# Latent query contraction: three full-array matmuls, or twelve in parts of the array with the tokens halved

**Profiler page.** One profiled execution on the slowest core, in us unless ns is written; L12 is line 12 of the kernel. 1 busy time (PEld: TensorE's weight loads), 2 busy tenths in 40 slices (PEclk: granted clock), 3 DMA queues, 4 the chain that ended last, 5 costly groups with the idle time before them and its releaser, 6 DMA issues.

```text
span 930.5 us, 16788 instructions
## 1 busy us (share of the span) xinstructions
PE 885.0 (95%) x5636; PEld 743.0 (80%) x5636; DVE 609.8 (66%) x1621; ACT 480.9 (52%) x1582; POOL 357.0 (38%) x304
## 2 busy tenths in 40 slices
PE   5999999999999999998999987899999999989998
PEld 4899999999999888786666655577777767789997
DVE  6577776777765375532556776766676753488887
ACT  3655655656562022334787782466666664443332
POOL 2243343333330010003456685667776663720000
PEclk9999999999999999999999999999999999989999
DMA  4011010110224103300000000000100110000000
GB/s 133 32 32 63 31 63 31 42 51 31 74 95 143 68 1 135 160 35 1 1 1 2 1 2 1 0 2 1 61 31 1 46 46 1 1 1 13 12 11 11
DMA packets 12277, 34.11 MB, mean 37 GB/s; under 512 B 2680, under 2 KB 7800, under 8 KB 11200
## 3 DMA queue, kind: packets, MB, share of 16 engines
q1 hardware_dynamic: 12224, 33.42, 10.2%
HBM read 32.36 MB, written 1.05 MB: 36 GB/s over the span
## 4 chain that ended last, share of the span: by engine, by line
PE 81%; DVE 8%; ACT 4%; POOL 3%; issue 3%; DMA 0%; SPq 0%; DVEq 0%; POOLq 0%; ACTq 0%
PE bank L1890 14%; PE bank L2407 7%; PE bank L2311 7%; PE bank L2000 5%; PE bank L2346 5%; PE bank L1902 4%; PE bank L2487 3%; PE bank L1938 3%; PE bank L2370 3%; PE bank L2381 3%; PE bank L2391 3%; PE bank L2359 3%; PE bank L1926 3%; PE bank L1913 3%; POOL work L742 2%
## 5 line engine op out<-in xcount | busy, mean ns | idle before, releaser
L690 POOL TENSOR_TENSOR norm<-norm,half 128x8 f32<-128x8 f32 x32 | 52.6, 1643 | 142.4 <-DVE norm L903 142.4
L1890 PE MATMUL bank<-W_hi,H_hi 128*128 128x384 f32 x256 | 94.2, 368 | 0.7 <-DVE H_lo L887 0.7
L780 POOL TENSOR_TENSOR work<-work,l_rc 128x512 f32<-128x512 f32 x64 | 65.3, 1042 | 63.5 <-DVE l_rc L1260 63.5
L1890 PE MATMUL bank<-W_hi,H_lo 128*128 128x384 f32 x256 | 86.9, 339 | 0.0
L1890 PE MATMUL bank<-W_lo,H_hi 128*128 128x384 f32 x256 | 86.8, 339 | 0.0
L1734 ACT ACTIVATE work<-bank,l_nm 128x256 f32<-128x256 f32 x128 | 58.9, 472 | 48.6 <-DVE l_nm L1254 48.2
L742 POOL TENSOR_TENSOR work<-work,a_rc 128x512 f32<-128x512 f32 x64 | 65.3, 1041 | 47.0 <-DVE a_rc L1193 46.7
L1254 DVE TENSOR_REDUCE l_nm<-bank 128x2 f32<-128x512 f32 x64 | 41.2, 686 | 46.7 <-PE bank L2359 46.7
L1487 ACT COPY work<-bank 128x512 f32<-128x512 f32 x64 | 37.5, 587 | 55.2 <-PE bank L1913 55.2
L667 POOL TENSOR_TENSOR ln_r<-ln_var,half 128x2 f32<-128x2 f32 x24 | 16.8, 698 | 125.1 <-DVE ln_var L854 125.1
L1690 ACT ACTIVATE work<-bank,a_nm 128x256 f32<-128x256 f32 x128 | 60.0, 502 | 6.9 <-DVE a_nm L1189 6.6
(11 more groups left out here) (260 smaller groups left out, 2644.2 us busy)
## 6 DMA issues: line engine op xcount, KB each, us to landing
HN<-in_w_head SPq DMA_DIRECT2D x14, 512.0 KB, 3.2
work<-in_qkv_b SPq DMA_DIRECT2D x16, 192.0 KB, 3.5
o_w<-in_o_w SPq DMA_DIRECT2D x1, 2048.0 KB, 10.1
big<-in_wq SPq DMA_DIRECT2D x1, 2048.0 KB, 11.9
o_w<-in_wo_T SPq DMA_DIRECT2D x1, 2048.0 KB, 16.8
big<-in_e_gu SPq DMA_DIRECT2D x1, 2048.0 KB, 7.5
work<-in_wkc SPq DMA_DIRECT2D x1, 1536.0 KB, 7.2
big<-in_qr_T SPq DMA_DIRECT2D x1, 1536.0 KB, 6.6
```

Source lines behind the costliest of these rows:

```text
L690: nc.gpsimd.tensor_tensor(norm[:, 1, a, :], norm[:, 0, a, :], half[:, 0:NT], ALU.pow).then_inc(ss_pow, 1)
L780: nc.gpsimd.tensor_tensor(l_p[:, n], l_p[:, n], l_rc[:, n, :].unsqueeze(2).broadcast_to([P, TB, S]), ALU.mult).then_inc(lp_ok, 1)
L1890: ins = mm(PJ[t % 3][:, 0:3 * D0], x_part[:, k, cols], w_part[:, j, k, 0:3 * D0], start=(k == 0 and m == 0), stop=(k == KT - 1 and m == 2))
```

**Old kernel.**

| what | before |
|---|---|
| median of 3 runs | 934.17 us (933.75 to 935.42) |
| profiled execution | 932.5 us, span 930.5 us |
| granted PE clock, mean | 0.993 of full speed |
| PE busy | 885.0 us (95%) |
| DVE busy | 609.8 us (66%) |
| ACT busy | 480.9 us (52%) |
| POOL busy | 357.0 us (38%) |
| chain that ended last | PE 81%, DVE 8%, ACT 4%, POOL 3%, issue 3% |

**Computes.**

```python
q_r = jnp.einsum('bshq,hqr->bhsr', q_big, W_qr)   # q_big: queries after w_kc_q and rope, 192 numbers a head
k_r = jnp.einsum('bld,hdr->bhlr', kv_r, W_kr)
scores = jnp.einsum('bhsr,bhlr->bhsl', q_r, k_r)
attn = jax.nn.softmax(scores, axis=-1)
ctx_c = jnp.einsum('bhsl,bld->bhsd', attn, kv_r)
```

**Patch.** The rows of Gw and of the query tiles are laid out anew: in the first two of the three tiles rows 0 to 63 belong to the first head and rows 64 to 127 to the second, while the third keeps its order. For the first two tiles PE then runs four 64x64 matmuls of 256 tokens each, one for each head and half of the tokens: the head chooses the row group and the result bank, the token half the column group. The third tile takes four matmuls of 128 rows and 64 columns. The results lie in two banks, bank 2 and one more, which for all but the first chunk is bank 0 or 1, shared with `latent_tile`. Two waits on PE keep the shared bank in order, and a third stands before the last `latent_out`s. The splits of ACT and DVE are four instructions of 64x256 instead of two of 64x512. The fused weights A are made by two matmuls (128 and 64 columns for each head) instead of one of 192.

```diff
-                for j in range(2):
-                    at, to = slice(XC * j, XC * j + XC), slice(XC - XC * j, 2 * XC - XC * j)
-                    v.wait_ge(lu_hi, 2 * n + j + 1)
-                    nc.vector.tensor_tensor(l_u[to, n % 2, j, :], LU[at, :], l_u[at, n % 2, j, :].bitcast(F32),
-                                            ALU.subtract).then_inc(lu_ok, 1)
+                for half in range(2):
+                    at, to = slice(XC * half, XC * half + XC), slice(XC - XC * half, 2 * XC - XC * half)
+                    cols = slice(S * half, S * half + S)
+                    for j in range(2):
+                        v.wait_ge(lu_hi, 4 * n + 2 * half + j + 1)
+                        nc.vector.tensor_tensor(l_u[to, n % 2, j, cols], query_banks(n)[j][at, 0:S],
+                                                l_u[at, n % 2, j, cols].bitcast(F32), ALU.subtract).then_inc(lu_ok, 1)
...
-                for j in range(2):
-                    at = slice(XC * j, XC * j + XC)
-                    nc.scalar.copy(l_u[at, n % 2, j, :], LU[at, :]).then_inc(lu_hi, 1)
+                for half in range(2):
+                    at = slice(XC * half, XC * half + XC)
+                    for j in range(2):
+                        nc.scalar.copy(l_u[at, n % 2, j, S * half:S * half + S], query_banks(n)[j][at, 0:S]).then_inc(lu_hi, 1)
...
                 for j in range(2):
-                    ins = mm(dst[:, 0:2 * Q2].rearrange("p (m j c) -> p m j c", m=BLOCKS, j=2)[:, :, j, :],
+                    mm(dst[:, 0:2 * P].rearrange("p (o j c) -> p o j c", o=2, j=2)[:, :, j, :],
+                       wq[:, 2 * p + j, k * P:k * P + P],
+                       wkc[:, 2 * p + j, 0:P].rearrange("p (o c) -> p o c", o=2), start=True, stop=True)
+                    ins = mm(dst[:, 2 * P:3 * P].rearrange("p (m j c) -> p m j c", m=2, j=2)[:, :, j, :],
                              wq[:, 2 * p + j, k * P:k * P + P],
-                             wkc[:, 2 * p + j, :].rearrange("p (m c) -> p m c", m=BLOCKS), start=True, stop=True)
+                             wkc[:, 2 * p + j, P:Q2].rearrange("p (m c) -> p m c", m=2), start=True, stop=True)
...
+                if o == 0 and n > 2:
+                    pe.wait_ge(lu_ok, 4 * (n - 1))
...
                 pe.wait_ge(lb_add, n + 1)
                 if n:
-                    pe.wait_ge(lu_ok, 2 * n)
-                for o in range(TILES):
-                    ins = mm(LU[:, :], Gw[:, chunk(n)[0], o, :], l_rot[:, o, :], start=(o == 0), stop=(o == TILES - 1))
+                    pe.wait_ge(lu_ok, 4 * n)
+                    pe.wait_ge(lb_rot, min(TILES * n + 5, TILES * CHUNKS))
+                p, dst = chunk(n)[0], query_banks(n)
+                for o in range(2):
+                    for j, half in ((0, 0), (1, 1), (0, 1), (1, 0)):
+                        rows, cols = slice(XC * j, XC * j + XC), slice(XC * half, XC * half + XC)
+                        mm(dst[j][cols, 0:S], Gw[rows, p, o, rows], l_rot[rows, o, S * half:S * half + S], start=(o == 0), stop=False)
+                for j in range(2):
+                    for half in range(2):
+                        cols = slice(XC * half, XC * half + XC)
+                        ins = mm(dst[j][cols, 0:S], Gw[:, p, 2, XC * j:XC * j + XC], l_rot[:, 2, S * half:S * half + S],
+                                 start=False, stop=True)
                 ins.then_inc(lu_mm, 1)
```

More of the change, by code:

```diff
@@ L128, in lay_out @@
         pair_dims[j, :, :, :, j] = g["L1_xattn_W_qr"][j::2, pairs].transpose(2, 0, 1).reshape(R2, HP2, BLOCKS, NQ)
+    halves = pair_dims[:, :, :, 0:4].reshape(2, R2, HP2, 2, 2, 2, NQ).swapaxes(4, 5).reshape(P, HP2, 2 * P)
+    pair_dims = np.concatenate([halves, pair_dims[:, :, :, 4:].reshape(P, HP2, P)], axis=2)
     heads = np.stack([g[f"L0_attn_{n}_w"].reshape(H0, D0, KT, P).transpose(0, 3, 2, 1)
@@ L156, in lay_out @@
         "wkc": g["L1_xattn_w_kc_q"][:, :, pairs].transpose(1, 0, 2),
-        "qr_T": pair_dims.reshape(P, HP2, 2 * Q2),
+        "qr_T": pair_dims,
         "kr_T": pair_keys.reshape(P, HP2, P),
@@ L182, in constants @@
     sin_q, cos_q = [w.T for w in tables(S, Q2)]
-    i_a = np.concatenate([np.arange(o, o + NQ) for o in (0, 0, NQ, NQ)])
+    i_a = np.concatenate([np.arange(o, o + NQ) for o in (0, NQ, 0, NQ)])
     i_b = i_a + Q2 // 2
@@ L373, in decoder, with query_banks @@
         LQ = bank[0:2]
-        LU = bank[2]
+        def query_banks(n):
+            return bank[2], bank[n % 2 if n else 6]
         LS = [b[:, :].rearrange("p (t l) -> p t l", t=TB) for b in bank[3:5]]
@@ L2352, in step_scores @@
                 at = S * (b % 2)
-                pe.wait_ge(lu_ok, 2 * n + 2)
+                pe.wait_ge(lu_ok, 2 * s + 2)
                 if s:
@@ L2449, in _ @@
                 if s in (STEPS - 3, STEPS - 2):
+                    pe.wait_ge(lu_ok, 4 * CHUNKS)
                     for t in {STEPS - 3: (0, 1), STEPS - 2: (2, 3)}[s]:
@@ L2452, in _ @@
                 if s == STEPS - 1:
-                    pe.wait_ge(lu_ok, 2 * CHUNKS)
+                    pe.wait_ge(lu_ok, 4 * CHUNKS)
                     ln_turn(5, 0, LNB[0])
```

**Forecast.** PE was taken to bound the cross-attention steps. The sum 934.2 - 9.5 (contraction) + 16 (wait) + 3.5 (weights A) gave 944 us, stated as 943 us, 8 times in 10 between 934 and 951 us.

**Effect.** Change in run time: +2.1%.

The changed kernel takes 954.30 us (951.99 to 956.82, 4 runs) against 934.48 us before (933.75 to 935.42, 4 runs): a ratio of 1.0212, 95% interval 1.0175 to 1.0249. The forecast was 943 us, with 951 us as the upper end of the range.

The account below looks back on a forecast made before the run.

Parts of the forecast that it names:

- The wait on the shared bank: Cross attention: `latent_tile(n, 0)` waits for DVE's `query_lo(n - 2)`; PE stands about 1.25 us in each of 13 chunks, 16 us.
- The contraction's gain: Cross attention: the contraction falls from 2.74 to about 2.15 us if quarters behave like four column groups; 16 save 9.5 us.
- The fused weights A: Weights stage: 64 records in 12.1 us become 128 shorter ones, some 19 us; half of the 7 us counted, 3.5 us.
- The price of 0.15 us for every record: Weights A: each of 128 shorter records priced as for 128 columns, some 19 us in all.
- The discount for idle time: Weights A: that stage also has waits to fill, so only half of the 7 us was counted.
- The further step down to 943 us: Whole kernel: the sum of 944 us lowered to 943 us, as the stall may come out shorter.
- The strongest way to a faster kernel: Quarters stream nearer 1.7 us (14 us saved), stall under 0.9 us (11.5 us), A hides in gaps: about 931 us; faster 0.12.
- The estimate of 1.76 us: DVE's four halves in the contraction's split: 0.44 us for each 256 elements, 1.76 us in all, until 609.3.

**Why the direction was right and the size wrong.**

The main cause of the 20 us is one wait: the first tile of a chunk must not be written before DVE has read the contraction's results out of the bank that they share. With that wait alone added to the kernel before, it took 951.3 us against 934.5. With every instruction of the changed kernel kept and the sharing moved to the chunk's second tile, 954.3 us became 936.1. The forecast, 943 us and at most 951 us, had this wait; it failed in the step that gave the contraction a gain of 9.5 us, and it had no term for the clock.

**The wait on the shared bank, forecast at 16 us: right in place and nearly in size, the size with some luck.** The prediction laid the end of four low parts against the start of the tile and said that PE stands for 1.25 us in each of 13 chunks. The trace shows the tile 1.23 us later. It stood at 0.41 us behind the start of the transposes and stands at 1.64 us now. Two errors nearly cancel in this: the four low parts (DVE's reads of the results) were put at 1.76 us and took 1.55, and the tile was to start at their end and starts 0.15 us behind it. The total is nearer to 17 us. The first of the 13 waits is longer (2.14 us of idle time against 0.98), because the values, a group of 1.08 us, don't stand ahead of it there. Moving the wait away gave 18.2 us. Nothing was given back later, as forecast: a chunk takes 0.86 us more than before, near the wait less the contraction's gain.

**The contraction's gain, forecast at 9.5 us: the step that failed most.** The prediction compared the length of record groups. The groups themselves came out as said: six full records took 2.74 us before, and sixteen records on quarters of the array 1.09 us and eight on column groups 1.08 us after, 0.57 us less together. But taken between the transposes ahead and the second record of the scores behind, the full form cost 3.13 us and the new one 2.79 us. That is 0.34 us less, or 5.4 us in 16 chunks, 4 us less than forecast. The overlap with the neighbours explains little of it. The old group's length held some 0.17 us of overlap (the six records follow each other every 0.43 us, 2.57 us in all), and the new groups' lengths held 0.13 us (each is followed by the next after 1.02 us). Most of the difference lies outside the groups, at both ends, where the form of the array now changes (from 128x128 to 64x64, to 128x64, and back to 128x128). The contraction's first record starts 0.53 us behind the start of the transposes instead of 0.43, and the first record of the scores is 0.22 us apart from the second instead of 0.12 us as between the later ones. The Trainium skill, in TensorEngine Tiling (Array Packing), Key Properties, says that a change of the tiling mode drains TensorE. The trace agrees: the weight load that opens the 128x64 form stands 0.39 us behind the last one, with no engine to wait for, where the loads of the old contraction stood 0.24 us apart. The Trainium skill, in the same page's Gotcha 1: PSUM Pressure, says that different row tiles cannot use one bank at the same time, which would be why the change takes two result banks. No run here tried one bank. A kernel with the contraction in parts, the wait moved away and the old weights A took 931.0 us, 3.5 us less than before; in executions of one mean clock, 0.989, the two were 4.2 us apart. So the gain is real, and about half of what was forecast.

**The fused weights A, forecast at 3.5 us by counting half of 7: measured 4.9 us.** With the two-part products alone the kernel took 939.4 us. A product's two records of 192 columns take about 0.33 us and its four of 128 and 64 about 0.45 us, so 32 products cost 32 x 0.12 = 3.8 us more at the upper clock level, not 7. The price of 0.15 us for every record was too high, since the 64-column ones are shorter. The discount for idle time was too large: PE's only wait among the products, 0.61 us, is what the longer products could fill. That leaves 3.2 us, and in executions of one mean clock, 0.989, the kernel with the two-part products alone was 3.2 us slower than the kernel before. The rest of the 4.9 us can be the clock, which fell once more in that stage (0.66 granted in 5 us, against 1.00 before): that can cost up to 1.7 us.

**What the sum left out: the clock.** In the changed kernel the granted clock averaged 0.987 in the profiled execution, against 0.993 before. That is 12.4 us of full clock not granted against 6.5, so the falls can cost up to some 6 us. Two of the changed kernel's four executions took 952 us with a mean of 0.987, and two took 956.7 us with 0.981. The kernel before varies alike: in 20 more executions it took 931.7 us at 0.994 and 934.7 to 936.4 us at 0.987. At one mean clock, 0.987, two executions of the changed kernel took 952.0 us and three of the kernel before 935.8 us on average. The terms above without the clock give 17 - 5.4 + 3.2 = 15 us, near these 16 us; the lower clock goes with the rest of the 20 us. The waits alone don't explain the lower clock: with the waits gone the mean was still 0.984 to 0.989 in ten executions. What makes it fall is not shown.

**The sum again.** With measured terms, 934.5 + 17 - 5.4 + 4.9 = 951 us, where the 4.9 us holds one fall of the clock already, and the clock can account for the remaining 3 us, though no run changes the clock alone. The forecast's own sum was 944 us. The further step down to 943 us, on the thought that the stall may be shorter, had no row behind it. A range up to 951 us left no room for a smaller gain and a lower clock at once. The strongest way to a faster kernel asked for a wait under 0.9 us, a contraction of 1.7 us and weights hidden in gaps. The first two didn't come, and of the weights 0.6 us was hidden.

**What to carry to other kernels.**

When a result moves into a bank that another stage fills, write down for both orders of the queues when the last reader ends and when the next writer is due. Here the same instructions cost 954.3 us with the bank shared with a tile due 1.2 us too early, and 936.1 us with it shared with the next tile, due 1.8 us later. Price a new form of a matmul group from the record ahead of it to a record behind it, not by the length of the group, for here a change of form cost some 0.1 us at each end, outside the group. Price what the new layout asks of the stages that make its inputs, too: here they took back 4.9 us, nearly the whole gain of 5.4 us. They need not: with the old products and ScalarE putting their columns in order, the kernel took 931.0 us instead of 936.1.

**What the hardware showed that was not expected.**

- Quarters of the array (64x64, four at a time) reach the same pace as four column groups of 32: sixteen float32 records of 256 columns in 1.09 us, against 1.07 us. The two-group form takes as long for eight records, 1.08 us.
- Splitting VectorE's reads of 64x512 in halves costs little: 1.55 us for four of 64x256, against 1.41 us for two of 64x512. The estimate of 1.76 us was too high. ScalarE's took 1.30 us, against 1.19 us.
- The mean granted clock varies between executions of one kernel, and the time with it: from 0.987 to 0.994 in the kernel before, where 0.007 went with some 4 us, and from 0.981 to 0.987 in the changed one, where 0.006 went with 4.7 us.
